# One block for both attentions, pairs formed by VectorE, the down matrix mixed in two rounded parts

## The chip, the cores and the metric

The kernel runs on the 8 cores of one Trainium2 chip. There are four sequences and two cores for each: both make the first layer of the whole sequence, and each the second layer of its own half; no core talks to another. The metric is the device time of one execution in microseconds, that of the slowest core, as the median of several runs. A core has TensorE (PE in the profile; PEld is its loading of weights), VectorE (DVE), ScalarE (ACT), GpSimd (POOL) and a queue that starts transfers (SP).

## What is computed

A post-norm transformer of two layers on x of 4 x 512 x 256 (float32). The parts around the change are the end of the first attention and the first feed-forward, whose input and hidden values go through a Walsh-Hadamard transform (fwht):

```python
x = _layernorm(x + _L0_attn_ref(x, L0_attn_Wq, L0_attn_Wkv, L0_attn_Wo), axis=-1)
x = _layernorm(x + _L0_ffn_ref(x, ...), axis=-1)
x = _layernorm(x + _L1_attn_ref(x, L1_attn_w_attn, L1_attn_w_proj), axis=-1)
x = _layernorm(x + _L1_ffn_ref(x, ...), axis=-1)
...
def _L0_ffn_ref(input, SU_ug, SU_dp, Wscale_ug, Wscale_dp, W_up, W_gate, W_down):
    x = fwht(x * SU_ug) / SCALE
    x_up = x @ W_up.T * (Wscale_ug[:INTER] * SCALE)
    x_gate = x @ W_gate.T * (Wscale_ug[INTER:] * SCALE)
    x = jax.nn.silu(x_gate) * x_up
    x = fwht(x * SU_dp) / SCALE
    x = x @ W_down.T * (Wscale_dp * SCALE)
    return x.reshape(input.shape)
```

The second transform is moved over to the down matrix ahead of time: its rows are transformed instead of the hidden values.

## The kernel before

Everything is in fp32 precision. Where it pays, an operand is written as a sum of two numbers of the rounded type (fp32r): ACT rounds it (a cast to fp32r), DVE or POOL subtracts to get the rest, and PE multiplies three terms, high by high, high by rest, rest by high (TERMS). A plain fp32 matmul stands as two instructions in the profile ("passes" in what follows).

A core holds its sequence of 512 rows as four row tiles of 128 (t = 0 to 3) and the 256 features as two halves of 128 (kc = 0, 1). "Half 0" and "half 1" are the row tiles 0, 1 and 2, 3; HALF is 256 rows.

The program is written by hand, engine by engine, in two blocks: the first attention is one, and everything behind it (f0: first feed-forward, a1: second attention, f1: mixture of experts) is the other. At the end of a block all engines meet. Within a block every engine works through its own list in order, and semaphores are what they wait for each other with. The memory of the first attention's tiles is given to tiles of the later stages.

At the attention's end, PE multiplies its output by w_out (put_out, L401): 16 k for each of the four row tiles, two passes each. When a tile is done, DVE adds it to x_all (L715) and takes its statistics; for each half it then makes the variance, POOL the root (root, L210), and DVE the normalised rows (norm_rows, L153). For half 0 PE then turns the normalised rows (turn_in, L181, four transposes), ACT scales them by the signs (scale_in, L187), PE mixes them with the 128x128 Hadamard matrix had (mix_in, L193: two outputs, each from both halves of the features, with had or its negative), ACT rounds (round_in, L199), and DVE takes the rest (rest_in, L205). For half 1 the same comes at the start of the second block.

The first feed-forward has eight units of 128 hidden values. For a unit u, hide (L965) makes a gate tile and an up tile of 512 rows, six matmuls each; units 0 and 1 are made in two halves of 256 rows. ACT takes the tanh (L1026), DVE the gated value (L1058) and the product (L1063), ACT rounds the product (L1017), POOL takes the rest of it (L1095), which frees the product's buffer, one of two. PE may start unit u only when product u - 2 is there, and product u waits for POOL's rest of unit u - 2. Behind the rest of unit 2, POOL also subtracts the weights of the second attention (L1099) after ACT has cast them (L1033).

The down matrix (128 x 8 x 256) has been scaled and combined over its eight chunks by POOL during the attention (dp_mixed); the transform within a chunk is left to PE: mix_down (L954), four pieces of 512 columns in plain fp32, one behind each of the units 0 to 3, whose results ACT rounds (L1010) and DVE subtracts (L1050). When all units are done, descend (L984) multiplies the hidden values by it.

## Time and profile before

| | us |
|---|---|
| Median of 3 runs (351.12 to 351.95) | 351.47 |
| Profiled execution | 350.94 |
| Its span, slowest core (core 3) | 349.1 |
| Spans of the 8 cores | 346.2 to 349.1 |
| Busy in the span: PE / DVE / ACT / POOL | 332.4 / 235.3 / 211.6 / 161.8 |
| End of the attention's projection to the second block's start | 215.1 to 219.0 |
| From there to the end of the units | 219.0 to 247.75 |

All times of the trace are microseconds from the start of the span of core 3. An engine can be busy and not be what the end waits for; so the chain of work that ended last, and what an engine waited for, are read beside the busy times. Ends of matmuls are modelled, and matmuls overlap: the time that a row of many takes, divided by their number, is what one costs.

### The profile page before, as it was taken

What the parts mean: (1) busy time and instruction counts of PE and PEld (TensorE: products, weight loads), DVE (VectorE), ACT (ScalarE), POOL (GpSimd) and SP (SyncE); (2) the same over time, 40 slices, a digit from 0 to 9 for tenths busy, and PEclk for the clock granted to TensorE, in tenths of its full rate; (3) what the DMA queues carried; (4) which work ended last, traced back from release to release, by engine and by line L of the source; (5) the groups of instructions that cost most, each with busy time, mean ns of one, the idle gap of its engine ahead of it and who ended that gap; (6) DMA issues with size and microseconds to landing.
All of it is one profiled execution on the core that took longest, in us unless ns stands there. A gap on an engine that the chain in (4) does not pass through costs nothing. (4 is left out here: it accounts for less than half of the span.)

```text
span 349.1 us, 6961 instructions; the slowest of 8 cores (346.2 to 349.1 us)
## 1 busy us (share of the span) xinstructions
PE 332.4 (95%) x2261; PEld 272.1 (78%) x2261; DVE 235.3 (67%) x730; ACT 211.6 (61%) x553; POOL 161.8 (46%) x209
## 2 busy tenths in 40 slices
PE   8969999999999999999999999899999899998993
PEld 3759788796977969778797877777998767758992
DVE  3488889798888979889753034274366788643984
ACT  3267978889788896978774201384434697812430
POOL 0634254367676667735120101039864896411431
PEclk9989999999999999999999999999999999999999
DMA  7279211011010010100000000300363023000000
GB/s 215 71 205 318 85 45 32 1 49 30 2 31 3 0 32 1 33 2 11 22 0 2 1 2 0 151 0 2 120 192 112 17 64 118 0 2 2 2 2 30
DMA packets 6515, 17.51 MB, mean 50 GB/s; under 512 B 1488, under 2 KB 2128, under 8 KB 6096
## 3 DMA queue, kind: packets, MB, share of 16 engines
q1 hardware_dynamic: 6480, 17.07, 16.2%
q8 instruction: 19, 0.31, 0.4%
q14 instruction: 16, 0.13, 0.1%
HBM read 16.81 MB, written 0.26 MB: 49 GB/s over the span
## 5 line engine op out<-in xcount | busy, mean ns | idle before, releaser
L523 ACT ACTIVATE a_probs<-bank,a_nmax 128x256 f32<-128x256 f32 (+3 forms) x128 | 66.9, 531 | 12.9 <-DVE a_nmax L616 10.5
L616 DVE CUSTOM_DVE_ANT_0 bank<-bank,mask_rows 128x256 f32<-128x256 f32 (+3 forms) x128 | 60.9, 509 | 11.3 <-PE bank L352 11.0
L352 PE MATMUL bank<-a_k_t,a_q_t 128*128 128x256 f32 (+2 forms) x256 | 62.1, 351 | 2.2 <-ACT a_probs L523 1.2
L531 ACT COPY a_probs_t<-bank 128x512 f32<-128x512 f32 x64 | 36.6, 589 | 24.6 <-PE bank L368 24.2
L368 PE MATMUL bank<-ident,a_probs 128*128 128x128 f32 x320 | 50.0, 276 | 0.0
L733 POOL TENSOR_TENSOR a_qk<-a_q_cos,a_q_sin 128x320 f32<-128x320 f32 x32 | 27.9, 872 | 39.5 <-DVE a_q_sin L607 39.3
L368 PEld LDWEIGHTS bank<-ident,a_probs 128*128 128x128 f32 x320 | 39.2, 142 | 4.9 <-ACT a_probs L523 1.3
L352 PEld LDWEIGHTS bank<-a_k_t,a_q_t 128*128 128x128 f32 x256 | 39.1, 192 | 5.0 <-issue 2.7
L317 PE MATMUL bank<-a_w_qkv,x_t 128*128 128x384 f32 x192 | 39.8, 346 | 0.9 <-issue 0.9
L388 PE MATMUL bank<-a_probs_t,a_v 128*64 128x512 f32 (+3 forms) x256 | 38.0, 439 | 0.7 <-ACT a_spread L535 0.7
L317 PEld LDWEIGHTS bank<-a_w_qkv,x_t 128*128 128x128 f32 x192 | 32.8, 190 | 2.2 <-issue 1.1
L388 PEld LDWEIGHTS bank<-a_probs_t,a_v 128*64 128x64 f32 x256 | 17.1, 136 | 21.2 <-issue 18.8
L401 PE MATMUL bank<-a_w_out,a_o_t 128*128 128x256 f32 x128 | 29.0, 381 | 0.0
L401 PEld LDWEIGHTS bank<-a_w_out,a_o_t 128*128 128x128 f32 x128 | 23.8, 190 | 3.4 <-issue 0.3
L523 ACT ACTIVATION_READ_ACCUMULATOR a_probs<-bank,a_nmax 128x1 f32 x128 | 26.1, 204 | 0.0
L965 PE MATMUL bank<-x_t,ug 128*128 128x512 f32 (+1 forms) x120 | 25.5, 366 | 0.2 <-DVE x_t L205 0.2
L965 PEld LDWEIGHTS bank<-x_t,ug 128*128 128x128 f32 x120 | 19.5, 188 | 5.6 <-issue 2.2
L646 DVE TENSOR_TENSOR a_q_t<-bank,a_q_t 64x512 fp32r<-64x512 f32 x32 | 22.0, 689 | 1.0
L630 DVE COPY a_probs_t<-bank 128x256 f32<-128x256 f32 x32 | 13.5, 421 | 13.3 <-PE bank L368 13.3
L605 DVE TENSOR_TENSOR a_q_cos<-bank,a_rope 128x320 f32<-128x320 f32 x32 | 15.7, 492 | 9.9 <-PE bank L317 8.6
L1367 DVE CUSTOM_DVE_ANT_0 bank<-bank,mask_rows 128x256 f32<-128x256 f32 (+1 forms) x32 | 17.6, 573 | 4.5 <-PE bank L1210 4.4
L1313 ACT ACTIVATE raw_room<-bank,a_nmax 128x256 f32<-128x256 f32 (+1 forms) x32 | 18.8, 610 | 2.1 <-DVE a_nmax L1367 2.1
(165 smaller groups left out, 644.1 us busy)
## 6 DMA issues: line engine op xcount, KB each, us to landing
a_w_raw<-in_w_qkv SPq DMA_DIRECT2D x8, 384.0 KB, 4.4
w_raw<-in_w_experts SPq DMA_DIRECT2D x5, 512.0 KB, 3.6
a_ug_raw<-in_w_ug SPq DMA_DIRECT2D x8, 256.0 KB, 2.8
a_w_out<-in_w_o SPq DMA_DIRECT2D x1, 2048.0 KB, 12.5
raw_room<-in_w_experts SPq DMA_DIRECT2D x4, 512.0 KB, 4.6
down<-in_w_dp SPq DMA_DIRECT2D x1, 1024.0 KB, 6.8
raw_room<-in_w_qk SPq DMA_DIRECT2D x1, 1024.0 KB, 6.1
a_o_t<-in_x_cols SPq DMA_DIRECT2D x1, 512.0 KB, 4.1
```

The costliest lines, as they stand in the source:

```text
L317: mm = pe.matmul(project_bank(i, t)[:, 0:COLS], x_t[s][:, kc, t * P:(t + 1) * P], w_qkv[m][:, i % RING, kc, :], start=(s, m, kc) == (*TERM ...
L352: mm = pe.matmul(s_bank[c][:, col:col + wide], q_t[:, h, t * P:(t + 1) * P], k_t[m][:, 0:wide], start=(m == 0 and (t, col) == tiles[0]), s ...
L368: mm = pe.transpose(t_bank[c][:, col + (t - kt) * P:col + (t - kt + 1) * P], probs[:, h % 2, PROB_AT[t] + kt * P:PROB_AT[t] + (kt + 1) * P ...
L388: mm = pe.matmul(pv_bank[at:at + DH, kt * P:T], v[:, kt, :], probs_t[:, h, TURN_AT[kt]:TURN_AT[kt] + (TT - kt) * P], start=(kt == 0), stop ...
L401: mm = pe.matmul(out_bank[t][:, 0:D], o_t[:, k, t * P:(t + 1) * P], w_out[:, k, :], start=(k == 0), stop=(k == OUT_CHUNKS - 1))
L523: e = act.activation(probs[:, h % 2, PROB_AT[t]:PROB_AT[t] + w], s_bank[c][:, col:col + w], ACT.Exp, bias=nmax[:, h % 2, s:s + 1], scale=- ...
L531: act.copy(probs_t[:, h, 512 * c:512 * (c + 1)], t_bank[c][:]).then_inc(taken[c], 1)
L616: m = dve.tensor_tensor_reduce(at, at, mask_rows[:, T - (t + 1) * P:], -1.0, -MASKED, ALU.add, ALU.min, nmax[:, h % 2, s:s + 1])
L646: dve.tensor_tensor(q_t[DH:2 * DH, h, :], qk_bank[n][DH * j:DH * j + DH, :], q_t[0:DH, h, :].bitcast(F32), ALU.subtract).then_inc(q_t_read ...
L733: pool.tensor_tensor(qk[:, t, 0:QK, :].rearrange("p h d -> p (h d)"), q_cos[:, t % 2, :], q_sin[:, t % 2, :], ALU.add)
L965: mm = pe.matmul(dst[u % 2][:, lo:hi], ug[s][:, kc, at], x_t[m][:, kc, lo:hi], start=(s, m, kc) == terms[0], stop=(s, m, kc) == terms[-1])
L1313: act.activation(probs[:, h % AHEAD, PROB1_AT[s]:PROB1_AT[s] + KEYS[s]], s_bank[(h % 2) * OWN + s][:, 0:KEYS[s]], ACT.Exp, bias=nmax[:, h ...
```

## The change

The first attention becomes a function like the other three stages, and all four stand in one block: the engines no longer meet between them, and semaphores for single tiles take the place of that (SP asks for the second attention's weights when the attention's last sum is made, for instance). Besides:

- mix_in: DVE first forms the sum and the difference of the two halves of the features (pair_in), and PE then needs one matmul for each output instead of two.
- turn_in of half 0 stands on PE inside the projection of the last row tile, at its k = 10. The pairing of half 0 on DVE stands ahead of the last tile's addition, its rest_in between variance and root of half 1.
- mix_down: behind its last copy of the attention ACT rounds had, which holds only 1 and -1, and the prepared down matrix (had_r, down_high), and POOL subtracts to get down_low. PE mixes a piece with two fp32r matmuls. Pieces 0 and 1 stand right behind mix_in of half 0, pieces 2 and 3 behind mix_in of half 1, and no longer among the units; so do ACT's roundings and DVE's rests of them.
- hide takes its terms in another order (BY_WEIGHT: both weight parts by the rounded x first, then the weights by the rest of x), and waits for the rest of x only ahead of the last two matmuls of a tile.
- the gate half-tile of unit 0 stands ahead of the turn of half 1, the up half-tile behind it, then unit 1's first half, and only then mix_in of half 1.

```diff
@@ build
+        with ExitStack() as room:
+            down_low = sb("down_low", [P, 2, MT, D], F32R, room)[:, 1]
         down = sb("down", [P, 2, MT, D])
...
+        def pair_in(dve, n, xs):
+            dve.wait_ge(ff_scaled, (n + 1) * KC)
+            dve.tensor_tensor(xs[:, 2, :], xs[:, 0, :], xs[:, 1, :], ALU.add).then_inc(ff_paired, 1)
+            dve.tensor_tensor(xs[:, 1, :], xs[:, 0, :], xs[:, 1, :], ALU.subtract).then_inc(ff_paired, 1)
+
         def mix_in(pe, n, xs):
-            pe.wait_ge(ff_scaled, (n + 1) * KC)
-            for kc in range(KC):
-                for jc in range(KC):
-                    mm = pe.matmul(ff_bank[n][kc][:, 0:HALF], had[:, kc & jc, :], xs[:, jc, :], start=(jc == 0), stop=(jc == KC - 1))
-                mm.then_inc(ff_mixed, 1)
+            for kc, at in ((0, 2), (1, 1)):
+                pe.wait_ge(ff_paired, n * KC + kc + 1)
+                pe.matmul(ff_bank[n][kc][:, 0:HALF], had[:, 0, :], xs[:, at, :], start=True, stop=True).then_inc(ff_mixed, 1)
...
-        with ExitStack() as st:
+        def first_attention(st):
...
@@ attention, PE
-                    put_out(3, OUT_CHUNKS // 4).then_inc(out_done, 1)
-
-                    pe.wait_ge(normed, TT // 2)
-                    turn_in(pe, 0)
+                put_out(3, OUT_CHUNKS // 4, OUT_CHUNKS * 5 // 8)
+                pe.wait_ge(normed, TT // 2)
+                turn_in(pe, 0)
+                put_out(3, OUT_CHUNKS * 5 // 8).then_inc(out_done, 1)
...
@@ attention, ACT
+                act.wait_ge(projected, G0 * TT)
+                act.wait_ge(w_split, G0)
+                act.wait_ge(dp_mixed_ready, 1)
+                act.wait_ge(small_in, 16 * SMALL)
+                act.copy(had_r, had[:, 0, :]).then_inc(down_split, 1)
+                act.copy(down_high, dp_mixed).then_inc(down_split, 1)
...
@@ attention, DVE
                 def add(t):
+                    if t == TT - 1:
+                        pair_in(dve, 0, xs)
...
-                        norm_rows(dve, n, x_all, add, sums, 2 * n, stats_done, var_ready, rstd_ready, normed)
+                    norm_rows(dve, n, x_all, add, sums, 2 * n, stats_done, var_ready, rstd_ready, normed,
+                              (lambda: rest_in(dve, 0)) if n else None)
...
@@ attention, POOL
                 rest_ug(UG_STEPS - 1)
+                pool.wait_ge(down_split, 2)
+                pool.tensor_tensor(down_low, dp_mixed, down_high.bitcast(F32), ALU.subtract).then_inc(down_split, 1)
                 for n in range(2):
                     root(pool, n, var_ready, rstd_ready)
...
+        down_high = w_a1[0][:, 0:MT * D].rearrange("p (c d) -> p c d", d=D)
+        had_r = w_a1[1][:, 0:P]
...
@@ first feed-forward, SP
+                sp.wait_ge(sums0, TT)
                 sp.dma_start(a1_raw[:, 0:n_qk], w_qk1).then_inc(a1_in, 16)
...
@@ first feed-forward, PE
-                turn_in(pe, 1)
-
                 def mix_down(n):
 
                     after(pe, dp_ready, n - 1)
-                    pe.matmul(dp_bank[n % 2][:], had[:, 0, :], dp_mixed[:, 2 * n:2 * n + 2, :].rearrange("p c d -> p (c d)"),
-                              start=True, stop=True).then_inc(dp_had, 1)
+                    if n == 0:
+                        pe.wait_ge(down_split, 3)
+                    for m, part in enumerate((down_high, down_low)):
+                        mm = pe.matmul(dp_bank[n % 2][:], had_r, part[:, 2 * n:2 * n + 2, :].rearrange("p c d -> p (c d)"),
+                                       start=(m == 0), stop=(m == 1))
+                    mm.then_inc(dp_had, 1)
 
-                def hide(u, lo=0, hi=T):
+                def hide(u, lo=0, hi=T, parts=slice(0, 2)):
 
-                    pe.wait_ge(ff_x_ready, KC * hi // HALF)
+                    pe.wait_ge(ff_rounded, KC * hi // HALF)
...
+                            if m and kc == 0:
+                                pe.wait_ge(ff_x_ready, KC * hi // HALF)
...
-                hide(0, 0, HALF)
-                mix_in(pe, 1, xs)
+                pe.wait_ge(ug_split, UG_STEPS)
+                mix_down(0)
+                pe.wait_ge(sums0, TT - 1)
+                mix_down(1)
+                pe.wait_ge(sums0, TT)
+                hide(0, 0, HALF, slice(0, 1))
+                pe.wait_ge(normed_a0, TT)
+                turn_in(pe, 1)
+                pe.wait_ge(ff_x_ready, KC)
+                hide(0, 0, HALF, slice(1, 2))
                 hide(1, 0, HALF)
+                mix_in(pe, 1, xs)
+                mix_down(2)
+                mix_down(3)
                 for u in range(MT):
                     hide(u, HALF if u < 2 else 0)
-                    if u < MT // 2:
-                        mix_down(u)
...
```

Two places show how the lists now stand. The first is PE's list at the end of the attention: L401 (now L407) is the projection, L181 (L186) a turn, L193 (L202) a mixing of the input, L977 the two parts of a piece of the down matrix, L991 the units' matmuls. Before:

```order
632 L401 MATMUL bank<-a_w_out,a_o_t 128x256 [waits a0_o_ready]
633 L401 MATMUL bank<-a_w_out,a_o_t 128x256 x2
634 L401 MATMUL bank<-a_w_out,a_o_t 128x256 [waits a0_o_ready]
635 L401 MATMUL bank<-a_w_out,a_o_t 128x256 x11
636 L181 MATMUL bank<-ident,x_all 128x128 [waits a0_normed]
637 L181 MATMUL bank<-ident,x_all 128x128 x3
638 L193 MATMUL bank<-a_probs,had 128x256 [waits ff_scaled,small_in]
639 L193 MATMUL bank<-a_probs,had 128x256 x3
640 L273 UNCONDITIONAL_BRANCH
641 L1678 UNCONDITIONAL_BRANCH [waits barrier_Pool_Activation_PE_DVE_SP_release]
642 L181 MATMUL bank<-ident,x_all 128x128 x4
643 L965 MATMUL bank<-x_t,ug 128x256 [waits ff_x_ready]
```

and now:

```order
634 L407 MATMUL bank<-a_w_out,a_o_t 128x256 [waits a0_o_ready]
635 L407 MATMUL bank<-a_w_out,a_o_t 128x256 x5
636 L186 MATMUL bank<-ident,x_all 128x128 [waits a0_normed]
637 L186 MATMUL bank<-ident,x_all 128x128 x3
638 L407 MATMUL bank<-a_w_out,a_o_t 128x256 [waits a0_o_ready]
639 L407 MATMUL bank<-a_w_out,a_o_t 128x256 x5
640 L202 MATMUL bank<-a_probs,had 128x256 [waits ff_paired,small_in]
641 L202 MATMUL bank<-a_probs,had 128x256 [waits ff_paired]
642 L977 MATMUL bank<-w_a_0,w_a_1 128x512 [waits down_split,ug_split]
643 L977 MATMUL bank<-down_low,w_a_1 128x512
644 L977 MATMUL bank<-w_a_0,w_a_1 128x512 [waits a0_sums]
645 L977 MATMUL bank<-down_low,w_a_1 128x512
```

The turn moved in among the projection's passes, the end of the block is gone, and down pieces and a gate half-tile stand ahead of the second turn. The second place is PE's list from the second turn on (L965, now L991: units; L954, now L977: down matrix). Before:

```order
642 L181 MATMUL bank<-ident,x_all 128x128 x4
643 L965 MATMUL bank<-x_t,ug 128x256 [waits ff_x_ready]
644 L965 MATMUL bank<-x_t,ug 128x256 x11
645 L193 MATMUL bank<-xs_room,had 128x256 [waits ff_scaled]
646 L193 MATMUL bank<-xs_room,had 128x256 x3
647 L965 MATMUL bank<-x_t,ug 128x256 [waits ff_x_ready]
648 L965 MATMUL bank<-x_t,ug 128x256 x11
649 L965 MATMUL bank<-x_t,ug 128x256 [waits ff_x_ready]
650 L965 MATMUL bank<-x_t,ug 128x256 x11
651 L954 MATMUL bank<-down,had 128x512
652 L965 MATMUL bank<-x_t,ug 128x256 [waits ff_x_ready]
653 L965 MATMUL bank<-x_t,ug 128x256 x11
```

and now:

```order
648 L991 MATMUL bank<-x_t,ug 128x256 [waits ff_x_ready]
649 L991 MATMUL bank<-x_t,ug 128x256
650 L186 MATMUL bank<-ident,x_all 128x128 [waits a0_normed]
651 L186 MATMUL bank<-ident,x_all 128x128 x3
652 L991 MATMUL bank<-x_t,ug 128x256 [waits ff_rounded,ff_x_ready]
653 L991 MATMUL bank<-x_t,ug 128x256 x3
654 L991 MATMUL bank<-x_t,ug 128x256 [waits ff_x_ready]
655 L991 MATMUL bank<-x_t,ug 128x256
656 L991 MATMUL bank<-x_t,ug 128x256 [waits ff_rounded]
657 L991 MATMUL bank<-x_t,ug 128x256 x3
658 L991 MATMUL bank<-x_t,ug 128x256 [waits ff_x_ready]
```

The pieces of the down matrix no longer stand behind single units, and the mixing of half 1 has come behind the first half of unit 1.

## Rows read from the trace of the kernel before

**Rows 1.** Stages: stretch, length, busy (count) of PE, PEld, DVE, ACT, POOL; clock, DMA.

```profile
215.10:219.00 3.90, 2.37 (x12) 1.61 (x10) 2.02 (x7) 1.58 (x4) 0.69 (x1) 1.00 0.00 0
219.00:247.75 28.75, 28.52 (x140) 22.72 (x141) 14.72 (x23) 15.26 (x25) 13.53 (x8) 1.00 0.22 83
```

**Rows 2.** Chain that ended last, feed-forward: start, length (us), engine, tile, line.

```profile
219.86 1.68 PE bank L965 x12
221.54 1.73 PE bank L193 x8
...
226.12 0.86 PE bank L954 x2
226.98 1.42 PE bank L965 x12
...
236.57 11.34 PE bank L965 x48
247.92 6.77 PE bank L984 x57
```

**Rows 3.** Timeline, attention's end: start, length (us), engine, line, operation, [idle before].

```profile
204.01 11.06 PE L401 MATMUL bank<-a_w_out,a_o_t 128*128 128x256 f32 x50
...
210.98 0.74 DVE L153 TENSOR_SCALAR x_all<-x_all,moments,rstd 128x256 f32<-128x256 f32 x2 [0.82 <-POOL rstd L210]
...
214.91 0.60 PE L181 MATMUL bank<-ident,x_all 128*128 128x128 f32 x4
215.11 0.42 DVE L715 TENSOR_TENSOR x_all<-bank,x_all 128x256 f32<-128x256 f32 x1 [2.48 <-PE bank L401]
215.39 0.84 ACT L187 ACTIVATE a_probs<-bank,su_in 128x256 f32<-128x256 f32 x2 [18.14 <-PE bank L181]
...
217.45 0.74 DVE L153 TENSOR_SCALAR x_all<-x_all,moments,rstd 128x256 f32<-128x256 f32 x2 [0.81 <-POOL rstd L210]
...
219.01 0.33 SPq L939 DMA_DIRECT2D raw_room<-in_w_qk  x1
...
219.05 0.63 PE L181 MATMUL bank<-ident,x_all 128*128 128x128 f32 x4 [0.72 <-PEq L273]
219.05 0.76 DVE L205 TENSOR_TENSOR x_t<-bank,x_t 128x256 fp32r<-128x256 f32 x2 [0.87 <-PEq L273]
```

**Rows 4.** Timeline, queues of ACT, DVE and POOL.

```profile
196.64 0.60 ACT L535 COPY a_spread<-bank 128x512 f32<-128x512 f32 x1
...
210.24 0.70 POOL L210 TENSOR_TENSOR rstd<-var,half 128x2 f32<-128x2 f32 x1 [12.13 <-DVE var L148]
...
225.44 0.69 ACT L1026 ACTIVATE down<-bank,gate_half 128x512 f32<-128x512 f32 x1 [1.76 <-PE bank L965]
...
226.89 0.75 DVE L1063 SCALAR_TENSOR_TENSOR down<-bank,unit_scale,gated_room 128x512 f32<-128x512 f32 x1
227.01 0.59 ACT L1010 CAST dp<-bank 128x512 fp32r<-128x512 f32 x1 [0.88 <-PE bank L954]
...
229.78 2.34 ACT L1033 CAST w_a<-raw_room 128x2560 fp32r<-128x2560 f32 x1
...
235.63 1.28 POOL L1095 TENSOR_TENSOR f_hidden<-down,f_hidden 128x512 fp32r<-128x512 f32 x1 [1.05 <-ACT f_hidden L1017]
...
236.87 5.72 POOL L1099 TENSOR_TENSOR w_a<-raw_room,w_a 128x2560 fp32r<-128x2560 f32 x1
...
243.99 0.75 DVE L1063 SCALAR_TENSOR_TENSOR down<-bank,unit_scale,gated_room 128x512 f32<-128x512 f32 x1 [1.75 <-POOL f_hidden L1095]
...
250.75 4.74 POOL L1091 TENSOR_TENSOR w_early<-raw_room,w_early 128x1024 fp32r<-128x1024 f32 x2
```

**Rows 5.** Page (weight load), then timeline: 24 matmuls of units and of keys.

```profile
L965 PEld LDWEIGHTS bank<-x_t,ug 128*128 128x128 f32 x120 | 19.5, 188 | 5.6 <-issue 2.2
...
222.92 3.20 PE L965 MATMUL bank<-x_t,ug 128*128 128x256 f32 x24
...
260.18 3.17 PE L871 MATMUL bank<-x_t,w_a 128*128 128x256 f32 x24
```

More of the change, by code:

```diff
@@ L811, in build @@
+            return sync, tensor, scalar, vector, gpsimd, xs
+        with ExitStack() as room:
+            a0_sync, a0_tensor, a0_scalar, a0_vector, a0_gpsimd, a0_xs = first_attention(room)
+        w_a1 = [sb(f"w_a1_{n}", [P, A1_COLS], F32R) for n in range(2)]
+        down_high = w_a1[0][:, 0:MT * D].rearrange("p (c d) -> p c d", d=D)
+        had_r = w_a1[1][:, 0:P]
         dp = [sb(f"dp{n}", [P, MT, D], F32R) for n in range(2)]
-        w_a1 = [sb(f"w_a1_{n}", [P, A1_COLS], F32R) for n in range(2)]
@@ L1010, in round_down @@
                     act.copy(dp[0][:, 2 * n:2 * n + 2, :].rearrange("p c d -> p (c d)"), dp_bank[n % 2][:]).then_inc(dp_rounded, 1)
+                round_down(0)
+                round_down(1)
                 scale_in(act, 1, xs)
                 round_in(act, 1)
+                round_down(2)
+                round_down(3)
                 def round_hidden(u):
@@ L1052, in rest_down @@
                                       ALU.subtract).then_inc(dp_ready, 1)
-                for n in range(2):
-                    rest_in(dve, n)
+                rest_down(0)
+                rest_down(1)
+                pair_in(dve, 1, xs)
+                rest_in(dve, 1)
+                rest_down(2)
+                rest_down(3)
                 for u in range(MT):
@@ L1673, in _ @@
             def _(sp):
+                a0_sync(sp)
                 f0_sync(sp)
@@ L1679, in _ @@
             def _(pe):
+                a0_tensor(pe)
                 f0_tensor(pe)
```

951 lines of the change are left out of this document (474 added, 477 removed).

## The prediction, made before the changed kernel ran

> **What bounds the kernel now.** I read the stages first, then the chain, then the queues of the engines that the change touches. The table of stages [rows 1] shows TensorE (PE) busy for 28.52 us of the 28.75 us in which the first feed-forward block mixes its input and makes its eight units, at a granted clock of 1.00; ahead of that, in the 3.90 us around the hand-over from the attention, it is busy for only 2.37. The chain that ended last [rows 2] says the same in order: from 219.86 through the units to the descent, which begins at 247.92 and runs 6.77 us, the pieces are PE matmuls, one behind the other, and nobody is waited for. So PE work taken out of that stretch moves the end until another engine comes late, and the hand-over is a second, smaller place where time can go.
>
> **The attention's end.** Before, PE makes 50 passes of the output projection in 11.06 us [rows 3], 0.221 each, until 215.07 (a k of a row tile is two passes). Now the turn of the first half stands inside: the first 38 passes take 8.41 us, to 212.42. The first half is normalised at 211.72 (210.98 and 0.74), so the turn (0.60) doesn't wait and ends at 213.02; the last 12 passes take 2.65, to 215.67. That is 0.60 later, exactly the turn's length. Under these passes lie the scaling (before it began 0.48 behind the turn and took 0.84: now 212.9 to 213.7) and the new pairing on VectorE (DVE), which has been free since 212.63 (2.48 before 215.11). For two 128x256 additions between SBUF tiles there is no row; the nearest are 0.42 us for one with a PSUM operand and 0.74 for two scalings of SBUF tiles [rows 3], so I take 0.8 for two, to 214.5, a microsecond ahead of 215.67. Up to 1.9 us they would still be hidden, and below nothing they can't be.
>
> The mixing then costs four passes instead of eight. The chain gives eight 1.73 us [rows 2], 0.216 each, so 0.87: until 216.54. From the last addition to the normalised second half DVE needed 3.08 us before (215.11 to 218.19), and this now starts at 215.7: 218.8. The two subtractions (rest_in) that now stand between variance and root take 0.76 us, and DVE stood idle there for 0.81 while POOL took the root [rows 3], so they are hidden; without that cover they would put the second turn off by 0.76. In the meantime PE mixes two of the four pieces of the down matrix and makes half a unit's gate tile (0.94 and 0.71, priced below: to 218.2), and idles some 0.6 us. The second turn starts at about 218.85, against 219.05 before, where the end of the block released PE, DVE and the DMA queue within 0.04 us of each other, and PE had stood for 0.72 [rows 3]. One block instead of two therefore brings little by itself, **0.2**; what it allows is the work ahead of the turn.
>
> **What the new parts cost elsewhere.** Rounding the down matrix (128x2048) and the 128 columns of had goes to ScalarE (ACT) behind its copy that ends at 197.24, POOL's subtraction behind that. Neither size has a row. For ACT 2560 columns took 2.34 us: at most that for the 2176, and 2.0 by the columns, so until 199.3. For POOL 2560 took 5.72 and 1024 took 2.37 (4.74 for two) [rows 4], so 4.6 as an estimate, bounds 2.4 and 5.7, until 203.9. POOL's next task, the root at 210.24, came after 12.13 us of idling, so 6.3 us are left, and the first reader on PE comes at 216.5. Zero, as long as ACT stays idle there too; it was until 215.39 [rows 3]. The weights of the second attention are asked for at 216.1 instead of 219.01 [rows 3], and their cast at 229.78 had waited for nothing [rows 4]: zero as well.
>
> **The stretch from the second turn to the end of the units**, on PE:
> - Mixing the down matrix: four fp32 pieces of two passes, 0.86 each in the chain, 3.44. Now a piece is two passes in the rounded type, whose 512 columns take 11.34 us for 48 [rows 2], 0.236 each. Two pieces stay in the stretch: 0.94. Saved 2.50.
> - Mixing the second half: 1.73 becomes 0.87. Saved 0.86.
> - Half a unit's gate tile went ahead of the turn: six matmuls of 256 columns at 0.118 (twelve take 1.42). Saved 0.71.
> - The turn was followed by a wait for DVE (0.81 from turn to matmul); without it 0.60. Saved 0.21.
> With the 0.2 of the earlier turn that is 4.5 us.
>
> **What is late next.** The feed-forward's other queues decide how much is kept. The second half of unit 0 begins at 218.85 + 0.60 + 0.71 + 1.42 + 0.87 + 0.94 = 223.4. Its tanh starts 0.7 and 0.2 later, 224.3; product 0 was ready 2.20 after the start of the tanh (225.44 to 227.64), so 226.5, and PE, which is done with both halves at 226.2, waits 0.3 for it. ACT then rounds product 0 (0.6, the price of a 512 column cast) and casts the attention weights (2.34): 229.4. Tanh, gate and product of unit 2 follow, again 2.2: 231.6; its rounding comes to 232.2, and POOL's rest of it (1.28) to 233.5. There POOL takes the 5.72 us subtraction of the attention weights, to 239.2, and the rest of unit 3, to 240.5 [rows 4]. Product 5 must wait for that, as it did before, when it came from 243.99 to 244.74, just as PE reached unit 7. Now it ends at 241.3, while PE, after five units of 2.83, reaches unit 7 at 240.6. PE waits **0.7**. This chain on POOL moves forward by only 3.4 us (236.87 to 233.5) while PE's own work moves by 4.5.
>
> Sum: 4.5 less 0.3 less 0.7 is **3.5 us**. Behind the units everything (the descent, POOL's two subtractions up to 255.49, root, projection) hangs on the end of the units or on POOL's last rest, and both move by 3.4 to 3.6; the descent itself waited for nobody. The profiled execution took 350.94 us, 1.84 over its span of 349.1 and 0.5 under the median of 351.47. The gain is one of absolute time, so the forecast is 351.47 - 3.5 = 348.0.
>
> **Rivals.**
> - *The stall at unit 7 doesn't come.* POOL's queue needs to be only 0.7 us earlier against PE, and PE's first 0.3 us wait to fall away too, for instance with quicker hand-overs in the first unit. Then 4.5 is kept: 347.0. Against it: in the trace product 5 waited 1.75 us for POOL already [rows 4].
> - *The start of the unit loop is late.* ACT rounds and DVE subtracts the last two pieces right ahead of the first tanh and the first gate (a rounding took 0.59 [rows 4]), and by the times above the second rounding ends at 223.4 + 0.2 + 0.6 = 224.2, just when the tanh can start. Whatever is late there goes through product 0 into POOL's chain in full. I bound it by two roundings more, 1.2 us: gain 2.3, 349.2.
> - *The rounded parts run at the fp32 price*, so that the change doesn't do what it says: two parts at 0.86 each, 1.72 for a piece, 3.44 for the two in the stretch, as before. Gain 1.0, 350.4. Against it: 48 matmuls of that type at 0.236.
> - *The added waits hold weight loads.* Each gate or up tile now waits once more, before its last two matmuls: 20 waits. A weight load takes 0.188 us [rows 5]; if each showed, 3.8 us would go and 351.5 stay: no change. Against it: the keys' projection has such a wait in each of its groups, and its 24 matmuls take 3.17 us against 3.20 for 24 of the units' without [rows 5]. By that reading the sum would be about zero, by the rows it is 3.5; the keys' rows speak for the rows.
> - *Slower:* POOL's new subtraction stands in its queue ahead of both roots. From 203.9 on, 6.3 us pass until the first root is held up, 0.7 more until the turn inside the projection waits, and the next 3.5 use up the gain. So it turns slower if the 2048 columns take over 15 us, 7.4 ns a column instead of 2.2. At four times the price (18.4 us) the root ends at 218.4 instead of 210.94, the turn waits 6.8 from 212.42 on, and the time is 351.5 + 6.8 - 3.5 = 354.8. No row of POOL comes near it.
>
> **How the numbers follow.** Forecast 0.55, no stall 0.15, late start 0.17, fp32 price 0.04, waits 0.04, slower 0.05. The first three lie between 347.0 and 349.2; 0.1 at either end for the scatter of the medians (351.12 to 351.95 before would allow more): the range is 346.9 to 349.3, and leaves out the other 0.13 and some edges. About 0.2%, 0.7 us, can be told from no change; so faster 0.91 (the fp32 price is still 0.3% faster), same 0.04, slower 0.05.
>
> **What would show it.** Right: turn of the first half inside the projection at 212.4; second turn near 218.9 with PE idle some 0.6 us ahead of it; each rounded part at 0.24 us; POOL's weight subtraction from about 233.5 to 239.2; product 5 behind it and an idle PE of 0.7 us ahead of unit 7; the first matmul of the descent at about 244.2 instead of 247.75, and the span at 345.6. Wrong: a root that waits for POOL's long subtraction, PE idle before each last pair of a tile, a first product later than 226.5, or a descent that has moved and an end that hasn't.

## The result, and the profile after

The changed kernel takes 348.48 us (median of four runs, 347.76 to 348.57) against 351.3 for the one before in the same comparison (four runs, 351.02 to 351.95): a ratio of 0.9913, 95% interval 0.9901 to 0.9925, that is 2.8 us faster. The forecast was 348.0 in a range of 346.9 to 349.3. Run once more beside other kernels, it took 347.92 against 351.14, a ratio of 0.9909 (0.9895 to 0.9924), or 3.2 us. The medians here and below are of the fast runs, and leave out four runs of 375 to 396 us in which the cores of one die ran at a lower granted clock than the others.

| | before | after |
|---|---|---|
| Profiled execution, us | 350.94 | 347.76 |
| Its span, slowest core (number) | 349.1 (3) | 345.9 (7) |
| Spans of the 8 cores | 346.2 to 349.1 | 344.5 to 345.9 |
| Busy in the span: PE / DVE / ACT / POOL | 332.4 / 235.3 / 211.6 / 161.8 | 329.2 / 236.6 / 213.3 / 166.4 |
| First addition onto x_all to first matmul of the descent | 40.4 | 36.8 |

The slowest core is now core 7, and its last projection begins 0.32 us later (204.33 against 204.01 in [rows 3]); that has to be taken off its times before they are compared with the forecast. Its timeline from the projection to the descent on PE (start, length, engine, line, operation, idle before):

```profile
204.33 8.47 PE L407 MATMUL bank<-a_w_out,a_o_t 128*128 128x256 f32 x38
212.63 0.60 PE L186 MATMUL bank<-ident,x_all 128*128 128x128 f32 x4
213.07 2.76 PE L407 MATMUL bank<-a_w_out,a_o_t 128*128 128x256 f32 x12
215.66 1.03 PE L202 MATMUL bank<-a_probs,had 128*128 128x256 f32 x4
...
216.75 0.39 PE L977 MATMUL bank<-down_low,w_a 128*128 128x512 f32 x1
216.98 0.39 PE L977 MATMUL bank<-w_a,w_a 128*128 128x512 f32 x1
...
218.99 0.66 PE L186 MATMUL bank<-ident,x_all 128*128 128x128 f32 x4 [0.39 <-DVE x_all L156]
...
223.39 2.98 PE L991 MATMUL bank<-x_t,ug 128*128 128x256 f32 x24
226.64 14.28 PE L991 MATMUL bank<-x_t,ug 128*128 128x512 f32 x60 [0.27 <-DVE down L1104]
241.64 3.05 PE L991 MATMUL bank<-x_t,ug 128*128 128x512 f32 x12 [0.72 <-DVE down L1104]
244.53 0.64 PE L1019 MATMUL bank<-dp,f_hidden 128*128 128x256 f32 x4
```

The turn of the first half stands among the projection's passes, a piece of the down matrix is two matmuls that start 0.23 apart, and the second turn has 0.39 of idle PE ahead of it, where 0.72 stood [rows 3]. The 24 matmuls of the units' halves take 2.98 with the added waits, against 3.20 without [rows 5]. The descent starts at 244.53; less the 0.32 that is 244.21, where 244.2 was forecast and 247.75 was the end of the units before.

The chain that ended last shows what is left to wait for among the units, and through which engines it goes (start, length, what):

```profile
226.64 4.46 PE bank L991 x18
...
231.12 0.41 ACT down L1065
...
231.71 0.62 ACT f_hidden L1056
...
232.39 1.29 POOL f_hidden L1134
233.68 5.67 POOL w_a L1138
239.35 1.26 POOL f_hidden L1134
...
240.75 0.76 DVE down L1104
...
241.64 3.05 PE bank L991 x12
```

Before, this stretch was PE from end to end [rows 2]. Now it runs from PE through tanh, the rounding and POOL's subtraction of the attention weights into product 5, and PE waits at unit 7: the new bound that the forecast named.

The quantity that all the runs below are read by is the stretch from the first addition onto x_all to the first matmul of the descent. The view by source line gives both ends (first and last start). Kernel before, core 3:

```profile
L715 DVE TENSOR_TENSOR x_all<-bank,x_all x4: 419/425/425, 207.4 to 215.1; 128x256 f32<-128x256 f32 x4
L984 PE MATMUL bank<-dp,f_hidden x96: 274/281/367, 247.8 to 260.1; 128*128 128x256 f32 x96
```

Changed kernel, core 7:

```profile
L727 DVE TENSOR_TENSOR x_all<-bank,x_all x4: 417/425/426, 207.7 to 215.9; 128x256 f32<-128x256 f32 x4
L1019 PE MATMUL bank<-dp,f_hidden x96: 274/283/367, 244.5 to 256.9; 128*128 128x256 f32 x96
```

40.4 became 36.8. On the other cores it is 40.3 or 40.4 before and 36.8 or 36.9 after, and from the first matmul of the descent to the end of the span 101.3 to 101.5 in both. So on every core the stretch gained 3.5, while the time shows 2.8 and 3.2. A third comparison, with a kernel that differs from the changed one only in waits without effect (the last run below), shows 3.6. What scatters is for the most part ahead of the stretch.

### The profile page after: what moved, and what is told of

It is laid out like the page before. It is cut to its first block, busy times and chain, and to the rows that moved or that the text cites. A ratio compares the mean times of both kernels' runs of the same rounds, so it can differ in the third digit from the quotient of the medians.

```text
span 345.9 us, 6946 instructions; the slowest of 8 cores (344.5 to 345.9 us)
## 1 busy us (share of the span) xinstructions
PE 329.2 (95%) x2253; PEld 271.5 (78%) x2253; DVE 236.6 (68%) x734; ACT 213.3 (62%) x555; POOL 166.4 (48%) x210
## 4 chain that ended last, share of the span: by engine, by line
PE 80%; DVE 6%; POOL 6%; issue 3%; ACT 3%; DMA 2%; POOLq 0%; DVEq 0%; ACTq 0%
PE bank L358 13%; PE bank L394 11%; PE bank L374 10%; PE bank L323 9%; PE bank L407 8%; PE bank L1569 5%; PE bank L1249 4%; PE bank L1262 3%; PE bank L991 3%; PE bank L346 3%; PE bank L383 2%; PE bank L1019 2%; PE bank L1284 2%; POOL w_a L1138 2%; DMA a_o_t<-in_x_cols 2%
## 5 line engine op out<-in xcount | busy, mean ns | idle before, releaser
L626 DVE CUSTOM_DVE_ANT_0 bank<-bank,mask_rows 128x256 f32<-128x256 f32 (+3 forms) x128 | 60.9, 509 | 11.4 <-PE bank L358 11.2
L745 POOL TENSOR_TENSOR a_qk<-a_q_cos,a_q_sin 128x320 f32<-128x320 f32 x32 | 27.9, 873 | 39.9 <-DVE a_q_sin L617 39.6
L323 PE MATMUL bank<-a_w_qkv,x_t 128*128 128x384 f32 x192 | 40.5, 350 | 0.4 <-issue 0.4
L407 PE MATMUL bank<-a_w_out,a_o_t 128*128 128x256 f32 x128 | 29.1, 381 | 0.0
L407 PEld LDWEIGHTS bank<-a_w_out,a_o_t 128*128 128x128 f32 x128 | 23.8, 190 | 3.3 <-issue 0.3
L991 PE MATMUL bank<-x_t,ug 128*128 128x512 f32 (+1 forms) x120 | 23.8, 353 | 1.0 <-DVE down L1104 1.0
L991 PEld LDWEIGHTS bank<-x_t,ug 128*128 128x128 f32 x120 | 19.4, 188 | 5.1 <-issue 1.6
```

Of the source, the lines that this page charges most:

```text
L323: mm = pe.matmul(project_bank(i, t)[:, 0:COLS], x_t[s][:, kc, t * P:(t + 1) * P], w_qkv[m][:, i % RING, kc, :], start=(s, m, kc) == (*TERM ...
L407: mm = pe.matmul(out_bank[t][:, 0:D], o_t[:, k, t * P:(t + 1) * P], w_out[:, k, :], start=(k == 0), stop=(k == OUT_CHUNKS - 1))
L626: m = dve.tensor_tensor_reduce(at, at, mask_rows[:, T - (t + 1) * P:], -1.0, -MASKED, ALU.add, ALU.min, nmax[:, h % 2, s:s + 1])
L745: pool.tensor_tensor(qk[:, t, 0:QK, :].rearrange("p h d -> p (h d)"), q_cos[:, t % 2, :], q_sin[:, t % 2, :], ALU.add)
L991: mm = pe.matmul(dst[u % 2][:, lo:hi], ug[s][:, kc, at], x_t[m][:, kc, lo:hi], start=(s, m, kc) == terms[0], stop=(s, m, kc) == terms[-1])
```

## The experiments

The runs were compared in three groups, each with its own runs of the kernel before: 351.14 in the first group (from "The same kernel once more" to "The second turn ahead of the work"), 351.28 in the second (POOL's halves and the three with idle matmuls in the first microseconds), 351.37 in the third. The changed kernel itself ran in the first group only. Where a run of the other two groups is called slower or faster than it, the time is set against its 347.92 there, and some 0.2 of the difference can be the group's; the stretch is the safer measure.

### The same kernel once more

No edit.

> The changed kernel once more, to settle how much of the 3.5 us of the forecast the time shows. From the first addition onto x_all to the first matmul of the descent the trace had 40.3 to 40.4 us before and 36.8 to 36.9 after, on every core. Theory (the stretch gains 3.5, and the rest is scatter of the attention ahead of it, where TensorE's granted clock falls from 1.00 to 0.50 for some 2 to 4 us near 20 to 28 us on some cores): the stretch again 36.8 to 36.9, 3.0 to 3.5 us less time than before, and a number of cores with the early fall that differs from the 8 of the first look. Rival (the change itself makes the early attention longer): the fall on all 8 cores again, 2.8 us less time or under.

347.92 us, 3.2 less than before; the stretch 36.8 on seven cores and 36.9 on one. The granted clock falls early on seven cores, not on core 0, whose span of 343.1 us is the shortest by 1.8.

From the first projection to the first addition the cores take 196.9 (core 0), 198.1 to 198.3 (five), and 199.0 and 199.1 (two on which the clock stays low longer). In the one profile of before, four cores fall (198.0 to 198.2) and four don't (196.5 to 196.8). The stretch doesn't scatter; what is ahead of it does. Whether the change makes the fall more frequent can't be told from one profile of before, but the spans of all cores in all runs of this group can be averaged: 348.1 before and 344.7 after, 3.4 less. So on the average core hardly more than 0.1 of the stretch's 3.5 is lost elsewhere. With idle matmuls in both (below) the question goes away.

### The down matrix mixed as before

```diff
-                    for m, part in enumerate((down_high, down_low)):
-                        mm = pe.matmul(dp_bank[n % 2][:], had_r, part[...], start=(m == 0), stop=(m == 1))
+                    pe.matmul(dp_bank[n % 2][:], had[:, 0, :], dp_mixed[...], start=True, stop=True)
...
                 for u in range(MT):
                     hide(u, HALF if u < 2 else 0)
+                    if u < MT // 2:
+                        mix_down(u)
```

ACT's roundings and DVE's rests of the pieces go back among the units as well, and the preparation on ACT and POOL is gone.

> The down matrix is mixed again as before, one fp32 product for a piece, behind units 0 to 3; the turn inside the projection, the pairing and the half gate tile ahead of the turn stay. Theory: 3.44 us of PE stand among the units instead of 0.94, the 0.7 us wait at unit 7 goes away, and 0.3 comes back in the first unit: the stretch from the first addition to the descent 39.0 instead of 36.85, 2.1 us slower than the changed kernel. Rival (two rounded passes cost what two fp32 passes cost, the gain comes from the order alone): no difference, 36.9. Rival (the units run at the pace of GpSimd, and PE work among them is hidden): under 1 us.

349.77 us, 1.9 slower than the changed kernel; the stretch 38.7 (38.8 on one core). On PE of core 0:

```profile
223.44 1.02 PE L971 MATMUL bank<-down,had 128*128 128x512 f32 x2
...
233.52 11.91 PE L984 MATMUL bank<-x_t,ug 128*128 128x512 f32 x48
245.27 1.00 PE L1009 MATMUL bank<-dp,f_hidden 128*128 128x256 f32 x7
```

The last four units run through without a stop: with more PE work among them, POOL's chain is in time. This part is worth 1.9 where 2.1 was expected, so the price of rounded passes holds, and part of what they save is given back at unit 7.

### The input mixed with four products

```diff
-                pe.wait_ge(ff_paired, n * KC + kc + 1)
-                pe.matmul(ff_bank[n][kc][:, 0:HALF], had[:, 0, :], xs[:, at, :], start=True, stop=True).then_inc(ff_mixed, 1)
...
+                for jc in range(KC):
+                    mm = pe.matmul(ff_bank[n][kc][:, 0:HALF], had[:, kc & jc, :], xs[:, jc, :], start=(jc == 0), stop=(jc == KC - 1))
...
-                    if t == TT - 1:
-                        pair_in(dve, 0, xs)
...
-                pair_in(dve, 1, xs)
```

> The input is mixed again with four products of a half, eight passes, and VectorE pairs nothing. Theory: 0.87 us more of PE ahead of the second half's additions and 0.87 in the stretch, of which the first was partly idle time before the second turn: the stretch from the first addition to the descent 37.85 instead of 36.85, 1.0 us slower than the changed kernel. Rival (the pairing on VectorE costs what the passes save, since TensorE waits for it): within 0.3 us of the changed kernel.

348.86 us, 0.9 slower; the stretch 37.8 (37.9 on two cores), 1.0 more. The pairing on DVE is hidden and the passes saved are a gain in full; the rival is out.

### The second turn ahead of the work

```diff
+                pe.wait_ge(sums0, TT)
+                pe.wait_ge(normed_a0, TT)
+                turn_in(pe, 1)
                 pe.wait_ge(ug_split, UG_STEPS)
                 mix_down(0)
-                pe.wait_ge(sums0, TT - 1)
                 mix_down(1)
-                pe.wait_ge(sums0, TT)
                 hide(0, 0, HALF, slice(0, 1))
-                pe.wait_ge(normed_a0, TT)
-                turn_in(pe, 1)
```

> Only the order on PE is changed: the second turn stands ahead of the first two pieces of the down matrix and of unit 0's half gate tile. Theory: PE idles some 2.1 us ahead of the turn instead of 0.39, and 1.65 us of work come after it: the stretch 38.5 instead of 36.85, 1.6 us slower than the changed kernel. Rival (it is the one block instead of two that gains, not the work put ahead of the turn): within 0.3 us of the changed kernel.

351.18 us: 3.3 slower, twice what was expected, and all that the change had brought. The stretch is 38.5 and 38.6 on two cores, as expected, and 39.9 to 40.1 on six. Timeline and two-microsecond rows (PE, PEld, DVE, ACT, POOL busy; granted clock, DMA share, GB/s) of core 0, one of the six:

```profile
218.53 1.09 PE L186 MATMUL bank<-ident,x_all 128*128 128x128 f32 x4 [2.40 <-DVE x_all L156]
...
221.12 3.35 PE L991 MATMUL bank<-x_t,ug 128*128 128x256 f32 x24
```

```profile
216.00:218.00 2.00, 0.13 (x1) 0.00 (x0) 1.75 (x8) 0.48 (x2) 0.69 (x1) 1.00 0.53 139
218.00:220.00 2.00, 1.47 (x6) 1.41 (x7) 0.38 (x2) 0.00 (x0) 0.00 (x0) 0.62 0.96 405
220.00:222.00 2.00, 2.00 (x9) 1.71 (x8) 0.71 (x2) 1.23 (x3) 0.00 (x0) 0.53 0.34 116
```

After 2.40 us without work the granted clock falls to its lower level (0.50 is 1.2 GHz of 2.4), the four transposes take 1.09 instead of 0.66 and the parts of the down matrix start 0.43 apart. On core 3, with the same gap of 2.40 ahead of the turn, the clock stays at 1.00. The theory that the next run puts to the test: the work ahead of the turn is worth its own 1.6 us and, on most cores, 1.5 more because it keeps PE from standing still.

### The second turn first, and the gap filled

```diff
                 pe.wait_ge(sums0, TT)
+                keep_clock(pe, dp_bank[0], 8)
                 pe.wait_ge(normed_a0, TT)
                 turn_in(pe, 1)
```

> The kernel with the second turn ahead of the down matrix' first pieces and the half gate tile again, with eight idle matmuls on zeros in the gap of PE ahead of the turn. In the run without them the stretch from the first addition to the descent was 38.5 us on two cores, as forecast, and 40.0 on six, where the granted clock fell to 0.62 and 0.53 in the two rows behind the gap. Theory (1.6 us is the work that no longer lies ahead of the turn, and 1.5 more is the lower clock that follows the gap): 38.5 on every core, 1.6 to 1.7 us slower than the changed kernel. Rival (the other 1.5 us is a wait that the order brings on six cores, such as for the weights' transfer): 40.0 on most cores, 3.3 us slower as before.

349.47 us, 1.6 slower than the changed kernel; the stretch 38.4 or 38.5 on every core. In the rows from 212 to 226 the granted clock is 1.00 on all eight, and the turn takes 0.66 again, as on core 1:

```profile
219.72 0.66 PE L186 MATMUL bank<-ident,x_all 128*128 128x128 f32 x4 [0.57 <-DVE x_all L156]
```

The idle matmuls do nothing but keep PE busy, so the 1.5 us was the clock.

### POOL's weight subtraction in two halves

```diff
-                    if u == 2:
+                    if u in (2, 3):
                         pool.wait_ge(a1_rounded, 1)
-                        pool.tensor_tensor(w_a1[1][:], a1_raw[:], w_a1[0][:].bitcast(F32), ...)
+                        at = slice((u - 2) * A1_COLS // 2, (u - 1) * A1_COLS // 2)
+                        pool.tensor_tensor(w_a1[1][:, at], a1_raw[:, at], w_a1[0][:, at].bitcast(F32), ...)
```

> GpSimd's subtraction of the attention weights (2560 columns, 5.71 us) is done in two halves, one behind the rest of unit 2 and one behind that of unit 3; all else as changed. Theory (unit 7 waits 0.7 us for product 5, which waits for GpSimd): each half 2.9 us, product 5 no longer held up, the 0.72 us of idle PE ahead of unit 7 gone, the stretch from the first addition to the descent 36.15 instead of 36.8, 0.65 us faster than the changed kernel. Rival (the wait at unit 7 has another cause, or the wait only moves to unit 7's own tanh or to the descent): 36.8, no difference.

347.13 us, ratio to before 0.9877 (0.9858 to 0.9896); the stretch 35.8 or 35.9, so 1.0 less and not 0.65. PE and POOL of core 0:

```profile
226.08 17.11 PE L991 MATMUL bank<-x_t,ug 128*128 128x512 f32 x72 [0.27 <-DVE down L1104]
243.02 5.15 PE L1019 MATMUL bank<-dp,f_hidden 128*128 128x256 f32 x42
```

```profile
233.10 2.96 POOL L1139 TENSOR_TENSOR w_a<-raw_room,w_a 128x1280 fp32r<-128x1280 f32 x1
236.00 1.30 POOL L1134 TENSOR_TENSOR f_hidden<-down,f_hidden 128x512 fp32r<-128x512 f32 x1
237.25 2.96 POOL L1139 TENSOR_TENSOR w_a<-raw_room,w_a 128x1280 fp32r<-128x1280 f32 x1
```

The stop at unit 7 is gone, and the cause of it shown. From the start of unit 2 to the descent PE now takes 16.94 (243.02 less 226.08), with the stop it took 17.89 (244.53 less 226.64): it cost 0.95, though its row says 0.72. Of the other 0.23, 0.16 is the end of the 60 matmuls ahead of the stop: at the pace of 16.94 for 72 they take 14.12 to the next one's start, and the row says 14.28. Where they follow each other, a matmul's row reaches that far into the next one's (the down matrix' parts above last 0.39 and start 0.23 apart), and at a stop it doesn't. The rest is within the 12 behind the stop, which take 2.89 instead of 2.82.

### Idle matmuls in the first microseconds, after and before

```diff
-                keep_clock(pe, s_bank[0], 5)
+                keep_clock(pe, s_bank[0], 9)
                 for c in (2, 0, 1):
                     score(0, 0, c)
+                keep_clock(pe, pv_bank, 5)
...
                     score(i, 1, 2)
+                    if i == 0:
+                        keep_clock(pe, pv_bank, 3)
                     beside(0)
```

> The changed kernel with idle matmuls on zeros put into three gaps of PE in the first microseconds: 9 instead of 5 behind the turns of the first keys and queries, 5 more behind the first head's scores, 3 more ahead of the next projection. Nothing of the result depends on them. Theory (the fall of the granted clock near 20 to 28 us comes after PE stood idle for two stretches of about a microsecond, and costs 1.4 us, or 2.2 where it is longer): the granted clock stays at 1.00 on all cores, the way from the first projection to the first addition takes 196.6 to 196.9 us on all of them instead of 198.0 to 199.1 on most, and the slowest core ends 1.6 to 1.9 us earlier: 346.0 to 346.4. The stretch stays 36.8. Rival (the fall comes whatever PE does there): the fall again, 348 or, with the matmuls in the way, more.

> The same idle matmuls in the kernel before. Theory: 1.4 us faster than the kernel before, 349.7, the stretch 40.4, and 3.5 us slower than the changed kernel with the same matmuls, since nothing scatters ahead of the stretch any more. Rival (the change makes the part ahead of the stretch longer): less than 3 us between the two.

345.74 us after (ratio to the unaltered kernel before 0.9841, 0.9825 to 0.9857), 349.41 before (0.9947, 0.9932 to 0.9963), both some 0.3 under what was expected. The clock stays at 1.00 on all 16 cores in these microseconds, and from the first projection to the first addition they take 196.5 to 196.8. With the fall gone, the difference of the two kernels is 3.7 us where 3.5 was expected, and the stretch is 36.8 (36.9 on one core) against 40.3 and 40.4. So the change doesn't lengthen what is ahead of it. What the plain comparisons show less than 3.5 goes with the early fall of the clock and with the scatter of where each core's first projection begins (7.5 to 9.4 in these two profiles). That fall on the changed kernel's core 7 (columns as above):

```profile
18.00:20.00 2.00, 1.14 (x7) 1.08 (x8) 1.65 (x4) 1.51 (x3) 0.73 (x5) 1.00 0.05 5
20.00:22.00 2.00, 0.76 (x5) 0.47 (x4) 1.95 (x9) 1.42 (x6) 0.00 (x0) 0.83 1.10 266
22.00:24.00 2.00, 1.58 (x6) 1.31 (x6) 1.90 (x6) 1.45 (x5) 1.04 (x1) 0.50 0.85 201
24.00:26.00 2.00, 2.00 (x9) 1.90 (x9) 0.45 (x2) 0.00 (x0) 0.78 (x1) 0.50 1.04 301
```

and the same place with idle matmuls:

```profile
18.00:20.00 2.00, 1.94 (x12) 1.21 (x10) 1.65 (x4) 1.58 (x3) 0.79 (x5) 1.00 0.00 0
20.00:22.00 2.00, 1.85 (x10) 0.88 (x9) 1.95 (x9) 1.36 (x5) 0.00 (x0) 1.00 0.65 214
```

PE is busy for 1.14 and 0.76 of two rows of 2.00, and then the clock is at its lower level just when there is work for all of a row. It isn't so on every core: on core 2 of the kernel before the two rows are 1.08 and 0.77, and the clock stays at 1.00.

### Both

> Both at once, the idle matmuls and GpSimd's subtraction in halves. Theory (they are independent): 1.6 to 1.9 and 0.65 add up, the stretch 36.15, 345.4 to 345.8, faster than both kernels. Rival (one hides the other): like the better of the two alone.

344.76 us (344.46 to 345.0), ratio to before 0.9812 (0.9796 to 0.9828): 1.0 under the idle matmuls alone and 2.4 under the halves alone. The two add up, and this kernel is faster than both that the document began with, by about twice what the change itself brought against the one before.

### POOL's new subtraction preceded by two more

```diff
                 pool.wait_ge(down_split, 2)
+                for n in range(2):
+                    pool.tensor_tensor(dp_raw, dp_mixed, down_high.bitcast(F32), ALU.subtract).then_inc(own_pool, 1)
+                    pool.wait_ge(own_pool, 9 + n)
                 pool.tensor_tensor(down_low, dp_mixed, down_high.bitcast(F32), ALU.subtract).then_inc(down_split, 1)
```

> GpSimd's subtraction of the down matrix' rounded part (2048 columns, 4.53 us) is preceded by two more of the same size into a buffer that nobody reads. It began at 199.63 and GpSimd then idled for 6.40 us before the first root at 210.56. Theory (the slower rival of the forecast: free until 7.0 us are used up, then in full): three end near 213.3, the root 2.8 us later, the turn inside the projection 2.2 us later, the stretch 39.0 instead of 36.8 where the clock holds, and 1.5 us more on cores where it falls behind the gap of 2.2 us; 2.2 us slower than the changed kernel, or 3.7. Rival (GpSimd's queue is not on the way): no difference, 36.8.

354.63 us, slower than the kernel before (1.0102, 1.0086 to 1.0117) and 6.7 slower than the changed one, where 2.2 or 3.7 was expected. The place was wrong: the first addition itself is 5.6 us late (202.3 to 202.4 after the first projection on the cores without an early fall, instead of 196.8). DVE and POOL of core 5:

```profile
197.50 9.12 POOL L821 TENSOR_TENSOR down<-down,w_a 128x2048 f32<-128x2048 f32 x2 [1.21 <-ACT w_a L597]
206.70 4.53 POOL L823 TENSOR_TENSOR down_low<-down,w_a 128x2048 fp32r<-128x2048 f32 x1
213.73 0.70 POOL L218 TENSOR_TENSOR rstd<-var,half 128x2 f32<-128x2 f32 x1 [2.50 <-DVE var L151]
```

```profile
202.93 3.72 DVE L714 TENSOR_SCALAR gate_half<-ffn_cols 128x8 f32<-128x8 f32 x1
206.68 0.17 DVE L716 SCALAR_TENSOR_TENSOR unit_scale<-gate_half,ffn_cols 128x8 f32<-128x8 f32 x1
206.88 4.37 DVE L719 TENSOR_TENSOR unit_scale<-unit_scale,ffn_cols 128x8 f32<-128x8 f32 x1
...
211.24 0.41 DVE L727 TENSOR_TENSOR x_all<-bank,x_all 128x256 f32<-128x256 f32 x1
```

Two of DVE's four small operations on SBUF tiles, which take 0.16 and 0.17 in the changed kernel, take 3.72 and 4.37, and end when POOL's second and third subtraction end (206.65 and 206.62; 211.25 and 211.23). POOL's root isn't late by its own queue, it waits 2.50 for DVE. PE then stands for 4.59 ahead of the turn of the first half:

```profile
215.26 1.12 PE L186 MATMUL bank<-ident,x_all 128*128 128x128 f32 x4 [4.59 <-DVE x_all L156]
```

The clock falls to 0.50 there (rows from 214 to 220), and the stretch is longer as well, 38.4 and 38.5 on the cores without an early fall instead of 36.8. From the turn to the first mixing it is 5.42 on core 5 and 3.03 in the changed kernel, 2.4 more at the lower clock; from the first addition to the turn it is 4.02 instead of 4.91, which gives 0.9 back.

### The turn of the first half behind the projection

```diff
-                put_out(3, OUT_CHUNKS // 4, OUT_CHUNKS * 5 // 8)
+                put_out(3, OUT_CHUNKS // 4).then_inc(out_done, 1)
                 pe.wait_ge(normed, TT // 2)
                 turn_in(pe, 0)
-                put_out(3, OUT_CHUNKS * 5 // 8).then_inc(out_done, 1)
```

> The turn of the first half stands behind the whole output projection again, as before, and not after 38 of its 50 passes; the rest is as changed, so VectorE pairs the first half ahead of the last addition, as in the changed kernel. Theory: PE idles some 1.6 us for the scaling and the pairing ahead of the first mixing, and the last addition waits for the pairing as well; the second turn comes 1.3 to 1.6 us later, the stretch 38.1 to 38.4 where the clock holds, and up to 1.5 more on cores where it falls behind the gap. 1.3 to 1.6 us slower than the changed kernel, or some 3. Rival (the turn costs its 0.6 us wherever it stands): no difference.

349.48 us, 1.6 slower; the stretch 38.2 on every core, 1.4 more. The gap ahead of the first mixing is shorter than expected, 1.32 on core 0 instead of 1.6, and the clock holds at 1.00 from 212 to 226 on every core:

```profile
214.84 1.10 PE L202 MATMUL bank<-a_probs,had 128*128 128x256 f32 x4 [1.32 <-DVE a_probs L196]
```

### The waits taken out of the units

```diff
                     pe.wait_ge(ff_rounded, KC * hi // HALF)
+                    if u > 1:
+                        pe.wait_ge(ff_x_ready, KC * hi // HALF)
...
-                            if m and kc == 0:
+                            if m and kc == 0 and u < 2:
                                 pe.wait_ge(ff_x_ready, KC * hi // HALF)
```

> From unit 2 on, PE waits for the rest of the input ahead of a unit and not again ahead of the last two products of each gate and up tile: 12 waits fewer in the middle of a unit, none of which can hold anything up by then. Theory (a wait that is met costs nothing there): no difference, 12 products of a unit 2.83 to 2.85 us as in the changed kernel, the stretch 36.8. Rival (such a wait keeps the next weight load from being pulled ahead, 0.188 us each): 2.3 us of PE less, of which GpSimd's queue leaves some 0.3.

347.78 us, the stretch 36.8 (36.7 on one core): no difference. Five units take what they took (core 1):

```profile
226.23 14.28 PE L993 MATMUL bank<-x_t,ug 128*128 128x512 f32 x60 [0.27 <-DVE down L1106]
241.26 3.03 PE L993 MATMUL bank<-x_t,ug 128*128 128x512 f32 x12 [0.75 <-DVE down L1106]
```

14.28 for 60 matmuls, with 10 such waits or with none.

## Why the prediction was right, and where it was not

**Turn inside the projection, pairing, mixing: right.** The turn is at 212.63 less 0.32, forecast 212.42. Undoing the turn's place costs 1.4 us of the stretch, undoing the mixing 1.0. The pairing (until 214.74) is done 0.9 ahead of the mixing at 215.66, and rest_in holds up only a weight load, by 0.23, ahead of a turn for which PE has to wait anyway.

**Second turn: right in time, short of its reason.** 218.99 less 0.32 is 218.67 instead of 218.85, with 0.39 of idle PE and not 0.6. The forecast counted the work ahead of the turn by its length alone and called the missing end of the block worth 0.2. The two runs with the turn first say that the work is worth 1.6 by its length, and 1.5 more on six cores because a gap of 2.40 us lets the clock fall. The sum didn't miss by this, as neither kernel has such a gap there; whoever rearranges these lines would miss by it. That one block alone brings 0.2 no run tests by itself. In the run with the turn first, on core 3, the second turn starts 11.4 behind the first addition (217.81 and 206.4), against 11.6 before, which agrees with it.

**Down matrix: right.** The rounded parts start 0.23 apart (forecast 0.24), so the rival by which they run at the fp32 price is out, and undoing this part costs 1.9 of the stretch.

**The stop at unit 7: right, but worth more than its row.** The loop of the units begins at 223.39 less 0.32, 0.3 earlier than forecast, and PE's first wait is 0.27 (0.3), so the rival of a late start didn't come about. POOL's weight subtraction starts at 233.64 less 0.32 (233.5), product 5 waits for it, and PE idles 0.72 (0.7). The sum is not hurt, as product 5 sets the start of unit 7; but a kernel without the stop gains 1.0 and not 0.7, so the rival without it was priced 0.3 too slow. In no run of the changed kernel did it come about; it took the subtraction in halves.

**The parts don't add up.** Undone one at a time they cost 1.9, 1.0, 1.6 and 1.4, together 5.9, while the whole gains 3.5. So each relies on the others. Presumably what goes beyond 3.5 is work that no longer fills a gap; no run undoes two at once, so this isn't shown.

**"The gain is one of absolute time, so the forecast is 351.47 - 3.5": the step that came out short.** The stretch gained its 3.5 on all cores, and the time 2.8. The time is that of the slowest core, and when a core comes to the stretch scatters by more than the forecast took. A fall of the clock some 180 us earlier costs 1.4 us on most cores that have it and 2.2 or a little more on some, and which cores have it differs from run to run; the first projection begins anywhere between 7.9 and 9.2 before and between 8.2 and 9.0 after. In the profile of before the slowest core had the shorter fall and began late (9.2); in the first profile of the changed kernel it had the longer one and began earlier (8.8), so that it came to the stretch 0.3 later. In the second profile two cores had the longer fall, but the slowest had the shorter one and lost 0.7 behind the stretch, for which no row gives a reason. The forecast took 0.1 for scatter; the three comparisons, 2.8, 3.2 and 3.6, ask for up to 0.7. Their intervals (2.6 to 3.5, 2.7 to 3.7, 2.8 to 4.0) all reach 3.5 or come to its edge. So the first comparison's 348.48 rather than 348.0 is in part the luck of one comparison.

**The slower rival: right to be unlikely, wrong in its point.** It said that 6.3 us pass from the end of POOL's subtraction until the first root is held up. The cover was read from POOL's queue alone. On the changed kernel's core 7, POOL and DVE stand like this:

```profile
199.63 4.53 POOL L820 TENSOR_TENSOR down_low<-down,w_a 128x2048 fp32r<-128x2048 f32 x1 [1.21 <-ACT w_a L597]
...
205.05 0.16 DVE L714 TENSOR_SCALAR gate_half<-ffn_cols 128x8 f32<-128x8 f32 x1
...
207.72 0.42 DVE L727 TENSOR_TENSOR x_all<-bank,x_all 128x256 f32<-128x256 f32 x1 [2.03 <-PE bank L407]
...
210.56 0.70 POOL L218 TENSOR_TENSOR rstd<-var,half 128x2 f32<-128x2 f32 x1 [6.40 <-DVE var L151]
```

The subtraction ends at 204.16, 0.9 ahead of DVE's first small operation, which a longer one would have held, as the run with two more shows. The four of them take some 0.65 from 205.05 on, so a single subtraction that is up to 2.9 us longer would still be free (an estimate: 207.72 less 0.65 less 204.16), and not one that is 6.3 or 7 us longer.

**Waits that hold weight loads: out.** With 12 waits fewer nothing changes. The rival started from the Trainium skill, page "TensorE: Matmul & The Clock Gate", section "Step-by-step: what each phase is for", which says that TensorE pulls a weight load ahead of the matmuls under way. That a wait which is already met keeps a load from being pulled is not borne out: these rows show no cost of it.

## What to carry to other kernels

Where a gap on PE is filled with real work, price the gap, not only the work: in this kernel a gap of 2.40 us cost 1.5 us more through the clock on six cores of eight, and idle matmuls in three gaps brought 1.9 us in the kernel before (349.41 against 351.28) and some 2.2 in the changed one (345.74 against 347.92, which is of another group). Price a stop by the time between the matmuls on either side, since its idle row leaves out a part. When a long operation is put on POOL, look for what DVE does on SBUF tiles at the same time, not only for what POOL does next.

## What the hardware showed that was not expected

- **DVE waits for POOL without a semaphore.** Operations of 128x8 on SBUF tiles took 3.72 and 4.37 us instead of 0.16 and 0.17, on every core, each until the end of a POOL subtraction of 2048 columns, to within 0.03 us. DVE operations with a PSUM operand were not held: in the changed kernel the gated value takes 0.69 and the product 0.75 under POOL's 5.71 us as elsewhere. The Trainium skill, page "SBUF — State Buffer", section "Who interferes with whom", says that VectorE and GpSimd share a pair of ports, which an operation holds for its whole length; a VectorE operation with two SBUF inputs, or in a mode that uses two ports, blocks until it is free. The 4.37 us row, a tensor_tensor with two SBUF inputs, agrees. The 3.72 us row is a tensor_scalar with one, and no row tells the mode that it ran in; its end agrees.
- **The clock fell on some cores and held on others behind the same gap.** With the same gap of 2.40 us it fell on six cores and held on two. In the first microseconds, with PE busy 1.14 and 0.76 of two rows of 2.00, it fell on between four and eight cores of a run; with idle matmuls in these gaps on none of 24.
